# Order of three engines in a gated linear attention loop: the gate's product before the next block's first product, one-hots before the third scan, decays before the rows

**Profile.** The page is one execution under the profiler, slowest core; times in us unless marked ns, Lnnn a source line. Parts: engine busy times, 40 slices in busy tenths (PEclk is TensorE's granted clock), DMA queues, the critical chain, the costliest instruction groups (busy, mean ns, idle before and its releaser), DMA issues.

```text
span 227.6 us, 4220 instructions
## 1 busy us (share of the span) xinstructions
PE 182.4 (80%) x1137; PEld 158.2 (69%) x1137; DVE 171.4 (75%) x550; ACT 121.0 (53%) x315; POOL 128.7 (57%) x141
## 2 busy tenths in 40 slices
PE   7759999987979989885863896999999999997100
PEld 5448886866668767664743786899989899996100
DVE  4789998998989989898864845576685675754554
ACT  4679798968694977666175114272633725411000
POOL 8406472649688595958757430544374655656600
PEclk9988999999999999999796599999999999999955
DMA  4999980001010000001001324051461642301957
GB/s 104 238 301 203 291 314 5 0 6 37 12 35 12 23 23 12 23 16 35 12 23 53 88 73 124 19 175 47 151 187 27 181 111 87 94 26 34 324 211 248
DMA packets 26130, 22.66 MB, mean 100 GB/s; under 512 B 2464, under 2 KB 21552, under 8 KB 26112
## 3 DMA queue, kind: packets, MB, share of 16 engines
q1 hardware_dynamic: 23712, 17.99, 28.6%
q0 software_dynamic: 2400, 4.47, 6.1%
HBM read 11.39 MB, written 11.61 MB: 101 GB/s over the span
## 4 chain that ended last, share of the span: by engine, by line
PE 39%; issue 16%; DVE 16%; DMA 10%; ACT 7%; POOL 6%; SPq 2%; POOLq 1%; DVEq 0%; ACTq 0%
PE bank L1427 13%; PE wide L1415 10%; DMA xe<-slots 5%; DVE state L808 4%; PE wide L1243 3%; POOL slots L387 2%; DMA late_picked<-late 2%; DMA late<-y,late_token 2%; DMA xall<-L_attn_x 2%; PE wide L1169 2%; PE bank L1402 2%; POOL r_silu L369 1%; DVE wide L797 1%; PE wide L1231 1%; SPq L255 1%
## 5 line engine op out<-in xcount | busy, mean ns | idle before, releaser
L416 POOL DMA_INDIRECT chosen<-y,tags x35 | 37.7, 1076 | 37.1 <-DVE y L1103 31.0
L359 POOL TENSOR_TENSOR qs<-state,qT 128x512 f32<-128x512 f32 x32 | 41.0, 1281 | 24.8 <-DVE state L808 24.4
L1243 PE MATMUL wide<-qs,pick 128*128 128x256 f32 x128 | 35.4, 400 | 8.0 <-POOL qs L359 7.9
L387 POOL DMA_INDIRECT slots<-rows,slot x32 | 32.0, 1000 | 15.3 <-issue 15.0
L1427 PE MATMUL bank<-w,h 128*128 128x128 f32 x320 | 37.3, 275 | 3.4 <-DVE h L1081 1.7
L1427 PEld LDWEIGHTS bank<-w,h 128*128 128x128 f32 x320 | 36.6, 192 | 3.9 <-issue 3.9
L808 DVE TENSOR_TENSOR_SCAN state<-decay,wide 128x512 f32<-128x512 f32 x32 | 38.7, 1210 | 0.8 <-ACT decay L493 0.7
L1243 PEld LDWEIGHTS wide<-qs,pick 128*128 128x128 f32 x128 | 23.1, 194 | 16.8 <-POOL qs L359 9.4
L1081 DVE TENSOR_TENSOR h<-h_relu 128x640 f32<-128x640 f32 x32 | 26.4, 825 | 5.5 <-ACT h_relu L673 5.0
L673 ACT ACTIVATE h_relu<-wide 128x640 f32<-128x640 f32 x32 | 22.4, 707 | 13.4 <-PE wide L1415 11.6
L1103 DVE TENSOR_SCALAR y<-bank,tags 128x128 f32<-128x128 f32 x40 | 13.5, 348 | 19.6 <-PE bank L1427 19.6
(11 more groups left out here) (195 smaller groups left out, 381.7 us busy)
## 6 DMA issues: line engine op xcount, KB each, us to landing
slots<-empty_rows SPq DMA_DIRECT2D x8, 325.0 KB, 8.8
xe<-slots SPq DMA_DIRECT2D x8, 325.0 KB, 3.3
w<-L_ffn_c_fc SPq DMA_DIRECT2D x8, 256.0 KB, 3.7
w<-L_ffn_c_proj SPq DMA_DIRECT2D x8, 256.0 KB, 3.8
picked<-chosen SPq DMA_DIRECT2D x4, 512.0 KB, 6.1
chosen<-zero_rows SPq DMA_DIRECT2D x7, 256.0 KB, 6.2
late<-zero_rows SPq DMA_DIRECT2D x4, 256.0 KB, 6.8
late_picked<-late SPq DMA_DIRECT2D x4, 256.0 KB, 3.7
```

Of the source, the lines that this page charges most:

```text
L359: nc.gpsimd.tensor_tensor(qs[:, j % 2, :].rearrange("p (e t) -> p e t", e=2), state[:, j % 2, :].rearrange("p (e t) -> p e t", e=2), qT[:, ...
L387: nc.gpsimd.indirect_dma_start(out=slots[0:experts * CAP, :], out_offset=bass.IndirectOffsetOnAxis(ap=slot[:, b, t, c:c + 1].bitcast(u32), ...
L416: nc.gpsimd.indirect_dma_start(out=chosen, out_offset=bass.IndirectOffsetOnAxis(ap=tags[:, b, j, 1:2].bitcast(u32), axis=0), in_=y[:, b, j ...
L1243: last = nc.tensor.matmul(OT[b][:, 0:T], pick[:, 2 * j + i, :, :], qs[:, j % 2, i * T:(i + 1) * T], start=(j == 0 and i == 0), stop=(j == ...
```

**Timings so far.**

- time, median of 3 runs: 229.46 us (227.67 to 229.5)
- profiled execution: time, span: 229.41 us, 227.6 us
- PE busy: 182.4 us (80%)
- DVE busy: 171.4 us (75%)
- ACT busy: 121.0 us (53%)
- POOL busy: 128.7 us (57%)

**Computes.**

```python
q, k, v = rmsnorm(x @ Wq), rmsnorm(x @ Wk), rmsnorm(x @ Wv)
g  = x @ Wg
gt = log_sigmoid(x @ Wgt) / 16
# per head: S_t = exp(g_t) * S_{t-1} + k_t^T v_t;   o_t = q_t @ S_t
o = rmsnorm(o)                       # per head
x = x + (silu(g) * o) @ Wo
# second half: router logits, top 2, rank in the expert's queue,
# scatter to expert buffers, h = relu(buf @ c_fc)^2, out = h @ c_proj, gather
```

**Patch.** GpSimd multiplies r_silu of block s before, and no longer after, the first product of block s+1. ScalarE computes the two decays and then the sigmoid ahead of the first set of normed rows; they came behind it, the sigmoid first. VectorE does the one-hots and the reciprocal of the routing ahead of the third scan instead of behind it (yT already stood ahead of that scan). No instruction is added or taken away.

```diff
@@ GpSimd, step
                     dispatch(s - 2, b, 0, 0)
+                if within(s, SEQS) and not (isinstance(s, int) and s == SEQS - 1):
+                    norm_gate(s, b)
                 if within(s + 1, SEQS):
                     read_out(s + 1, o, 0)
-                if within(s, SEQS) and not (isinstance(s, int) and s == SEQS - 1):
-                    norm_gate(s, b)
                 if within(s + 1, SEQS):
                     read_out(s + 1, o, 1)
@@ ScalarE, step
                 if within(s + 2, SEQS):
                     copy_xn(s + 2, b)
+                if within(s + 1, SEQS):
+                    decays(s + 1, o)
+                    sigmoid(s + 1)
                 if within(s - 1, SEQS):
                     normed_rows(s - 1, o, 0)
-                if within(s + 1, SEQS):
-                    sigmoid(s + 1)
-                    decays(s + 1, o)
                 if within(s, SEQS):
                     square_o(s, b)
@@ VectorE, step
                 if within(s - 1, SEQS):
                     gate_o(s - 1, o)
-                if within(s, SEQS):
-                    scan(s, b, 2)
                 if within(s - 2, SEQS):
                     one_hot(s - 2)
                     chance(s - 2, b)
+                if within(s, SEQS):
+                    scan(s, b, 2)
                 if within(s, SEQS):
                     key_value(s, b, 3)
```

**Effect.** The edit cost 1.0% of the run time.

| | before | after |
|---|---|---|
| time, median | 229.48 us (227.67 to 229.67, 4 runs) | 231.86 us (231.2 to 231.97, 4 runs) |
| profiled execution: span | 227.6 us | 230.1 us |
| ratio, 95% interval | | 1.010 (1.0062 to 1.0137) |

The change costs 2.38 us, or 1.0%. Busy times hardly move (PE 182.4 to 181.9 us, DVE 171.4 to 172.7 us); what changes is who waits. The first fence is from the profile of the kernel before: from its list of waits the one ahead of yT (us in total, times, longest), and two of the costliest groups (busy and mean ns of one, then the idle time just before the group and who ended most of it).

What follows compares the result with a forecast made beforehand. VectorE, almost never idle, was taken to bound the attention loop at 13.15 us a step. Loop +0.5, blocks 0, 1 and 6 +0.8, +0.3 and +0.7, ScalarE perhaps 0.2 lost: stated sum about +2.0, 231.4 us, range 228.3 to 233.6.

Steps and rivals of the forecast that it cites:

- VectorE's wait of 0.93 us ahead of yT: Loop step: the wait for r_silu goes but returns at the fourth product with k; the step stays at 13.15 us.
- The loop term: Four loop steps: the means and the log sum probably slip by 0.1 to 0.2 us; +0.5 us in all.
- Block 0: Outside the loop: r_silu waits for r_o, the first product ends near 30.65 instead of 28.87 us; +0.8 us.
- Block 1: Outside the loop: same form as the block before it, but TensorE comes later; +0.3 us.
- Block 6: Outside the loop: TensorE already waits 2.36 us for the product and runs slowly, without slack; +0.7 us.
- ScalarE and VectorE: Decays and sigmoid first: no gain, perhaps 0.2 us lost, partly absorbed; earlier one-hots release a count TensorE reaches later anyway.

**Why the prediction was right, and where its terms were off.**

**The outcome and its main cause.** The kernel became slower by 1.0%, from 229.48 to 231.86 us, where 231.4 us had been forecast. The main cause is GpSimd's new order: the multiplication of r_silu, put first, delays the next block's first product with q, and TensorE waits for that product. With GpSimd's order alone changed the ratio to the kernel before was 1.0076 (1.0027 to 1.0124); with it alone put back, and ScalarE's and VectorE's new orders kept, it was 1.0005 (0.9956 to 1.0054). Most of the cost sits in the three unrolled steps 0, 1 and 6, by the profiles: from a block's first scan to the next block's, the stretches that hold the late products made in steps 0 and 1 are 0.94 and 0.54 us longer than with r_silu first in the loop only, while the four loop steps grew by 0.20 us together against the kernel before. With r_silu first only in the loop the ratio was 0.9997 (0.9953 to 1.004). That run was still 1.0 us slower in the median than the one with GpSimd's order put back everywhere (229.34 and 228.34 us, same chip), so a smaller part belongs to the loop.

**Why the loop won nothing.** The prediction said that VectorE's wait of 0.93 us ahead of yT (the product of what TensorE summed with r_silu) would go and come back at the fourth product with k. For TensorE does its first reduction ahead of the fourth spreading of v, the first reduction needs the product that r_silu now delays by 0.73 us, and TensorE had only 0.76 us to spare. That is what happened. VectorE waits 3.7 us for the spreading matmuls and 1.6 us for the products ahead of the scans, instead of 4.9 us ahead of yT. A run with the spreading put ahead of the reduction in the changed kernel shows it: the wait at the product with k fell to none, and the loop steps from 13.1 to 13.4 us to 12.7 to 12.9. That is about 0.4 us a step less than before, not 0.93, as the third scan then waits for GpSimd's product. The Trainium skill ("PSUM — Partial Sum Buffer", section "Engine vs sequencer instructions") says that matmuls start and complete in program order and that the queues of the other three engines are strictly first in, first out. By that rule the spreading can't pass a reduction that waits, and the trace agrees: in the kernel after, the spreading matmuls ran behind a reduction that had waited 1.43 us for GpSimd, and with the two exchanged they were done first, and TensorE waited 0.98 us for the product behind them.

**The loop term.** Four steps were put at +0.5 us for a slip of the means and the log sum. The profiles show +0.20 us. The run with r_silu first in the loop only was slower by 0.94 us in the mean (95% interval 0.2 to 1.7) than the one with GpSimd's order put back everywhere. The forecast lies between the two, and the size of this term isn't settled.

**Block 0: right in kind and size, hidden by another term.** The forecast was that r_silu would wait for r_o, the product would end near 30.65 instead of 28.87 us, and 0.8 us would be lost. In the kernel after, r_silu waited for r_o, 0.9 us longer than the product would have waited for its state (28.70 and 29.63 us); the first product started behind it, and TensorE waited 1.27 us for it. The stretch from block 1's first scan to block 2's is longer by 0.94 us than with r_silu first in the loop only, and with GpSimd's order alone changed it is 1.01 us longer than before. Against the kernel before it is longer by only 0.25 us, since ScalarE's new order shortens it by 0.7 us (11.46 to 10.78 us with that order alone: scans start at 28.25 and 39.03 us).

**Block 1 was put too low.** +0.3 us was forecast, since TensorE came late to this reduction anyway. The stretch behind it (from block 2's first scan to block 3's) is longer by 0.54 us than with r_silu first in the loop only, and with GpSimd's order alone changed by 0.47 us than before. (Against the kernel before it is 0.83 us longer; 0.29 of that is ScalarE's order.) r_o came at 42.01 us there, TensorE ran out of work and waited 0.91 us for the product.

**Block 6: the longer wait came, its price isn't settled.** The forecast was no slack and +0.7 us. TensorE waited 3.03 us instead of 2.36, VectorE 1.47 us at the product with k instead of not at all, and the stretch from block 7's first scan to its fourth grew by 0.80 us. Its clock adds to it. The windows below show, for a stretch, the busy time of each engine and the granted clock (PEclk, the number before the last two), first in the kernel after:

```profile
107.00:110.36 3.36, 0.33 (x4) 0.13 (x3) 2.95 (x16) 2.68 (x8) 3.04 (x5) 1.00 0.12 40
110.36:114.29 3.93, 3.93 (x14) 3.55 (x15) 2.26 (x4) 0.00 (x0) 3.46 (x3) 0.57 0.05 17
```

and with GpSimd's order alone changed:

```profile
108.35:111.38 3.03, 0.00 (x0) 0.00 (x1) 2.30 (x8) 2.38 (x8) 2.97 (x4) 1.00 0.14 44
111.38:114.20 2.82, 2.82 (x14) 2.63 (x15) 2.57 (x8) 0.00 (x0) 2.63 (x3) 0.76 0.00 0
```

The same stretch from the first reduction to the fourth scan with r_silu behind the product in this step, first in the kernel before, where TensorE had waited 2.36 us:

```profile
107.21:111.01 3.80, 3.80 (x14) 3.40 (x15) 2.90 (x8) 0.05 (x1) 3.60 (x4) 0.55 0.05 18
```

and with r_silu first in the loop only, where it had waited 2.35 us:

```profile
108.36:111.71 3.35, 3.35 (x15) 3.06 (x16) 2.69 (x8) 0.02 (x1) 3.15 (x4) 0.70 0.00 0
```

Behind an equal wait of 3.03 us the clock was granted at 0.57 of full speed on average in the one and at 0.76 in the other, that is, at 1.2 GHz for most of the first stretch and for about half of the second, and the way to the fourth scan took 3.93 and 2.82 us. Behind the shorter wait it was 0.55 and 0.70, and 3.80 and 3.35 us. So the kernel before was measured with an early fall of the clock as well. Like compared with like, from block 7's first scan to its fourth, the step costs 0.80 us where the clock fell early in both (8.96 and 8.16 us), and 0.15 where it fell late in both (7.85 and 7.70 us, the first with VectorE's old order). The forecast of 0.7 fits the one and not the other.

**ScalarE and VectorE: right in sum.** No gain, perhaps 0.2 us lost, was forecast for decays and sigmoid ahead of the rows. With ScalarE's order alone the ratio was 1.0028 (0.9994 to 1.0062), no clear change. Inside, it loses about 0.45 us ahead of the first scan, where the gate product waits for the sigmoid (16.80 and 17.25 us in two executions that got x at the same time), and 0.29 us from block 2's first scan to block 3's (12.34 to 12.63 us), and it gains 0.7 us from block 1's to block 2's; that gain was not foreseen. For the one-hots nothing was forecast; with them and ScalarE's order changed and GpSimd's put back, the ratio was 1.0005. They were not run alone.

**The sum.** +2.0 us was forecast, +2.38 us measured. The forecast's own terms don't add up to +2.0 but to +2.3 (0.5, 0.8, 0.3 and 0.7), or +2.5 with the 0.2 lost on ScalarE, which would have been 231.8 to 232.0 us. The profiles give 0.20 for the loop, 0.94 and 0.54 for blocks 0 and 1, 0.15 to 0.80 for block 6 and nearly nothing for ScalarE: 1.8 to 2.5 us. Block 1 was too small in the forecast, and block 6 and the loop are known only roughly, so that the sum came out as close as it did is in part luck.

**What stays open.** How the loss divides between the loop and the unrolled steps is known only roughly: no run had r_silu first in the unrolled steps alone. Exchanging TensorE's spreading and reduction in the kernel before was expected to do nothing and measured 1.0089 (1.0047 to 1.0131). Its profiled execution shows loop steps and scans as long as before, but with this order of TensorE, in both kernels, 117.0 and 117.1 us passed from the last scan to the end, against 115.2 to 116.6 in the other six profiles. Why is not shown. It may also be why the shorter loop steps of the same exchange in the changed kernel (scans 1.6 us shorter in all than in the kernel before) did not make it faster than the kernel before (ratio 1.0008, 0.9955 to 1.0061).

**What to carry to other kernels.**

A wait that a profile shows on the busiest engine can be moved instead of removed: before an instruction is put ahead of another on a helping engine, follow the one that becomes later through the next engine's list as well, and compare its delay (0.73 us here) with the slack there (0.76 us). Look at the first and last steps of a pipeline apart from its loop: there the helper's inputs come at other times, and an early place in the list can turn into a wait for a late input (r_o in block 0, 0.9 us after the state was ready), behind which ready work stands. If the order of one engine is to change, the order of the engine behind it may have to change with it.

**What the runs showed of the hardware.**

After 2.4 to 3.0 us in which TensorE had no matmul, the granted clock fell to 0.5 (1.2 GHz), but not at the same time after the restart: within 0.5 us in the kernels before and after, and only after about 1.4 us with GpSimd's order alone changed and with r_silu first in the loop only. From the first reduction to the fourth scan it took 3.93 and 3.80 us in the former two, 2.82 and 3.35 us in the latter. One execution can therefore show a step up to about 1 us longer than another of nearly the same kernel, and a comparison of single profiles has to allow for it. The start of the first scan moved as well, between 16.21 and 18.02 us, largely with the time at which the last rows of x had landed (VectorE began on them between 9.50 and 10.60 us).
